# Softmax sums taken from ones beside v in the attention pass, rejoined by DMA, with one more pipeline slot

## The chip, the cores and the metric

The kernel runs on one core of a Trainium2 chip. The metric is device time in microseconds (us) of one execution, of which the profiler's span is a part. PE is TensorE, DVE is VectorE, ACT is ScalarE, POOL is GpSimd. SP is SyncE: it computes nothing, it issues every DMA of this kernel from one in-order queue.

## What is computed

64 independent samples, each a matrix x of 128 tokens by 256 features in float32, pass through three attention layers (16 heads of 16 features) and an MLP. Cut to what matters:

```python
# layer 0: cross attention from x to ctx; layer 1: self attention; layer 2: cross attention from x to ctx
q, k, v = ...projections of the (modulated) layer norm of x, or of ctx, 128 x 256 each...
s = q @ k.T / 4                 # per head, 128 x 128
attn = softmax(s, axis=-1)
out = attn @ v                  # per head, 128 x 16
x = x + (gate *) (out @ Wp + bp)
# at the end: x = x + gate * (gelu(modulated_layernorm(x) @ fc1 + b1) @ fc2 + b2)
```

## The kernel before, in words

Everything is hand-placed: each engine has its own instruction list, and semaphores join them. Time is cut into **slots** that exist only as the order of the code; `for slot in range(SLOTS)` runs on every engine, and in each slot an engine issues what its tasks of that slot say. A new sample starts every three slots (`STEP = 3`). The tasks of one layer of one sample are:

- `task_b`: PE projects q and k (`project_kq`, L705) and v (`project_v`, L713). ACT copies q and k out of PSUM (`kq_copy`, L459), DVE adds the bias to v (`v_copy`, L599), and SP spreads q and k over padded tiles `qp` and `kp` with two DMAs each (`pad_q` L317 and L318, `pad_k` L324 and L325), then writes a row of ones into `kp` (L327).
- `task_c`, a slot later: PE computes scores in the one large PSUM tile `ps_x` (`scores`, L690), DVE takes the negated row maximum (`row_max`, L547), PE transposes it (`transpose_max`, L739), DVE copies it (`max_copy`, L555), and SP writes it into `qp` with four DMAs (`pad_max`, L333).
- `task_d`, a slot later: PE computes the scores again, transposed and with the maximum subtracted through the extra row (`scores_transposed`, L732), ACT exponentiates them in two halves into `prob` (`exps`, L467), and PE multiplies by v (`attend`, L772) and by a matrix of ones (L777), which gives the softmax sums next to the results in `Y1`.
- `task_a`, a slot later: DVE inverts the sums and multiplies (`divide`, L538 and L541), PE projects (`project_out`, L720), DVE adds the residual and takes the statistics (`residual`, L568 to L577), POOL gives 1/sqrt (L393), DVE normalizes (`normalize`, L583), PE transposes (`transpose_x`, L761).

Layer l of a sample starts four slots after layer l - 1. Beside the three layers of three samples, each slot holds one of three extras, so slots come in three kinds, named here by them:

- **slot X** (slot number 1 modulo 3): the first MLP matrix product, two halves (`fc1`, L793), and the gelu on ACT.
- **slot Y** (2 modulo 3): the second (`fc2`, L803), and on DVE `finish` (L607, L610), which waits for all of it.
- **slot Z** (0 modulo 3): the transposes of the next sample's inputs (`transpose_inputs` L747, `transpose_context` L755), and their copies on ACT.

PE's order in a slot is scores, k and q, out, v, first half of the extra, transposed scores, transposed maximum, second half, transpose of x, attend. Scores of the next slot use the same `ps_x` as the exponentials of this one, and need the padded `qp` and `kp` that SP's DMAs of this slot fill.

## Time and profile before

| what | value |
|---|---|
| runs | 2173.83, 2175.32, 2175.4 us; median 2175.32 |
| the profiled execution | 2175.67 us, of which 2173.5 us are the span of the trace |
| PE, DVE, ACT, POOL busy | 95%, 68%, 49%, 16% of the span |
| granted TensorE clock, mean | 0.982 of 2.4 GHz |

The profiled execution is 0.35 us above the median of the runs. Its span is 2.2 us shorter than its own time. Busy shares are means over the whole span; the three kinds of slot have different limits, so the rows further down are taken slot by slot.

### The profile page before, as it was taken

The page shows a single profiled execution, that of the slowest core. Times are in us where ns is not written, and L with a number is a line of the kernel's source. Part 1 is how long each engine was busy: PE and PEld are TensorE (multiplying, and loading weights), DVE is VectorE, ACT ScalarE, POOL GpSimd, SP SyncE. Part 2 cuts the span into 40 slices and gives each one's busy share as a digit, 9 for nine tenths or more (in the row PEclk, how much of TensorE's full clock was granted, in tenths as well). Part 3 has the DMA queues.
Part 4 walks back from the last instruction along what each step waited for, and adds up shares of the span by engine and source line. Part 5 has one row for each costly group of instructions (what it writes and reads, how often), then busy time and mean ns, then how long its engine had stood idle before and what let it go on. Part 6 is the DMA issues. An engine that isn't in the chain of part 4 may idle for free.

```text
span 2173.5 us, 67362 instructions
## 1 busy us (share of the span) xinstructions
PE 2069.3 (95%) x27146; PEld 1725.7 (79%) x27146; DVE 1481.9 (68%) x2648; ACT 1070.5 (49%) x2305; POOL 350.3 (16%) x587
## 2 busy tenths in 40 slices
PE   4689999999999999999999999999999999999987
PEld 3578888888888888888888888888888888888875
DVE  1377777777777777776777777777677777777652
ACT  0235545555554554555555555455555555545533
POOL 0111111111111111111111111111111111111100
PEclk9699999999999999999999999999999999999998
DMA  5222222222223223222222322322222222232210
GB/s 191 65 82 78 75 83 78 71 82 78 80 73 87 77 75 84 78 70 83 78 71 83 85 77 76 85 78 71 83 78 73 80 85 77 74 87 78 61 45 18
DMA packets 247442, 170.12 MB, mean 78 GB/s; under 512 B 20704, under 2 KB 236960, under 8 KB 247008
## 3 DMA queue, kind: packets, MB, share of 16 engines
q1 hardware_dynamic: 247136, 165.81, 27.0%
q8 instruction: 220, 3.60, 0.7%
q14 instruction: 86, 0.70, 0.1%
HBM read 59.56 MB, written 8.65 MB: 31 GB/s over the span
## 4 chain that ended last, share of the span: by engine, by line
PE 89%; ACT 4%; issue 3%; DVE 3%; DMA 1%; SPq 0%; POOL 0%; ACTq 0%; DVEq 0%; POOLq 0%
PE ps_y L705 17%; PE ps_y L793 11%; PE ps_y L803 10%; PE ps_x L732 10%; PE ps_y L772 8%; PE ps_y L720 8%; PE ps_y L777 8%; PE ps_y L713 7%; PE ps_x L690 5%; ACT prob L467 3%; PE ps_y L761 1%; PE ps_y L747 1%; PE ps_y L739 1%; DVE rsum L538 1%; PE ps_x L649 1%
## 5 line engine op out<-in xcount | busy, mean ns | idle before, releaser
L467 ACT ACTIVATE prob<-ps_x 128x1024 f32<-128x1024 f32 x384 | 372.3, 1021 | 534.4 <-PE ps_x L732 534.4
L538 DVE RECIPROCAL rsum<-ps_y 128x256 f32<-128x256 f32 x192 | 337.5, 1758 | 331.8 <-PE ps_y L777 331.8
L547 DVE TENSOR_REDUCE nm<-ps_x 128x16 f32<-128x2048 f32 x192 | 438.3, 2283 | 14.1 <-PE ps_x L690 14.1
L459 ACT ACTIVATE q<-ps_y,cols 128x128 f32<-128x128 f32 x384 | 120.0, 363 | 474.8 <-PE ps_y L705 474.8
L393 POOL TENSOR_TENSOR rstd<-ve,eps_pow 128x1 f32<-128x1 f32 x192 | 104.3, 543 | 1444.8 <-DVE ve L577 1444.8
L793 PE MATMUL ps_y<-mlpT,w_fc 128*128 128x128 f32 x2048 | 256.6, 280 | 0.9 <-ACT mlpT L420 0.9
L793 PEld LDWEIGHTS ps_y<-mlpT,w_fc 128*128 128x128 f32 x2048 | 250.9, 197 | 4.8 <-ACT mlpT L420 1.3
L803 PE MATMUL ps_y<-w_fc,hT 128*128 128x256 f32 x1024 | 243.3, 381 | 2.5 <-ACT hT L476 2.5
L772 PE MATMUL ps_y<-prob,v 128*32 128x128 f32 x6144 | 222.5, 278 | 11.0 <-ACT prob L467 2.5
L732 PE MATMUL ps_x<-qp,kp 17*128 17x128 f32 x6144 | 227.8, 285 | 4.5 <-DMA qp<-nmT 1.8
L732 PEld LDWEIGHTS ps_x<-qp,kp 17*128 17x128 f32 x6144 | 193.0, 188 | 45.9 <-issue 38.6
L705 PE MATMUL ps_y<-xT,w_q 128*128 128x128 f32 x1536 | 225.4, 291 | 1.8 <-ACT cT L420 1.3
L803 PEld LDWEIGHTS ps_y<-w_fc,hT 128*128 128x128 f32 x1024 | 191.0, 192 | 26.3 <-ACT hT L476 2.8
L720 PE MATMUL ps_y<-w_o,oT 128*128 128x256 f32 x768 | 204.4, 389 | 7.3 <-DVE oT L541 7.1
L705 PEld LDWEIGHTS ps_y<-xT,w_q 128*128 128x128 f32 x1536 | 188.6, 194 | 17.6 <-issue 2.7
L777 PE MATMUL ps_y<-prob,consts 128*32 128x256 f32 x3072 | 202.5, 381 | 0.0
L772 PEld LDWEIGHTS ps_y<-prob,v 128*32 128x32 f32 x6144 | 153.3, 110 | 61.2 <-issue 34.8
L690 PEld LDWEIGHTS ps_x<-kp,qp 16*128 16x128 f32 x3072 | 103.7, 189 | 89.9 <-issue 89.9
L720 PEld LDWEIGHTS ps_y<-w_o,oT 128*128 128x128 f32 x768 | 130.8, 190 | 18.8 <-DVE oT L541 8.9
L476 ACT ACTIVATE hT<-ps_y,cols 128x128 f32<-128x128 f32 x512 | 139.2, 383 | 8.7 <-PE ps_y L793 7.9
L690 PE MATMUL ps_x<-kp,qp 16*128 16x128 f32 x3072 | 130.6, 287 | 11.3 <-issue 6.6
L777 PEld LDWEIGHTS ps_y<-prob,consts 128*32 128x32 f32 x3072 | 96.8, 111 | 33.3 <-issue 0.8
(78 smaller groups left out, 2607.4 us busy)
## 6 DMA issues: line engine op xcount, KB each, us to landing
gate<-gates_scratch SPq DMA_DIRECT2D x64, 512.0 KB, 3.9
qp<-q SPq DMA_DIRECT2D x192, 128.0 KB, 2.3
kp<-k SPq DMA_DIRECT2D x192, 128.0 KB, 2.3
qp<-q SPq DMA_DIRECT2D x192, 112.0 KB, 2.4
kp<-k SPq DMA_DIRECT2D x192, 112.0 KB, 2.4
qp<-nmT SPq DMA_DIRECT2D x768, 2.0 KB
x_in<-in_x SPq DMA_DIRECT2D x64, 128.0 KB, 2.1
c_in<-in_ctx SPq DMA_DIRECT2D x64, 128.0 KB, 2.2
```

The lines of the kernel that those rows point to most:

```text
L467: nc.scalar.activation(prob[:, :, 2 * t:2 * t + 2, :], x_of[:, :, 2 * t:2 * t + 2, :], ACT.Exp, scale=SCALE).then_inc(done[l], 1)
L538: nc.vector.reciprocal(flat(rsum[:, :, :]), Y1[:, D:2 * D]).then_inc(sum_inverted[l], 1)
L547: nc.vector.tensor_reduce(nm[slot % 2][:, :].rearrange("p (c g) -> p g c", g=G), x_of, AX.X, ALU.max, negate=True).then_inc(max_done[l], 1)
L690: last_op = nc.tensor.matmul(x_of[:, g, c, :], qp[l][r, c, :], kp[l][r, c, :], start=True, stop=True)
L705: last_op = nc.tensor.matmul(Y0[:, c0 + m * P:c0 + (m + 1) * P], w[:, t, m * P:(m + 1) * P], tile[:, t, :], start=t == 0, stop=t == KT - 1)
L713: last_op = nc.tensor.matmul(Y2[:, 0:D], src[:, t, :], w_v[l][:, t, :], start=t == 0, stop=t == KT - 1)
L720: last_op = nc.tensor.matmul(Y3[:, 0:D], oT[slot % 2][:, t, :], w_o[l][:, t, :], start=t == 0, stop=t == KT - 1)
L732: last_op = nc.tensor.matmul(x_of[:, g, c, :], kp[l][r, c, :].bitcast(F32), qp[l][r, c, :].bitcast(F32), start=True, stop=True)
L772: nc.tensor.matmul(Y1[32 * g:32 * g + 32, t * P:(t + 1) * P], v[l][:, 4 * t + g, 2 * e:2 * e + 2, :], prob[:, g, 2 * t + e, :], start=e == ...
L777: last_op = nc.tensor.matmul(Y1[32 * g:32 * g + 32, D:2 * D], ones_of[:, e, :], prob[:, g, e::2, :], start=e == 0, stop=e == 1)
L793: last_op = nc.tensor.matmul(dst[:, j * P:(j + 1) * P], w_fc1[:, t, m * P:(m + 1) * P], mlpT[:, t, :], start=t == 0, stop=t == KT - 1)
L803: last_op = nc.tensor.matmul(Y0[:, 0:D], hT[:, m, :], w_fc2[:, m, :], start=m == 0, stop=m == MT - 1)
```

## The change

- The weight tile `v` now holds, for each head, 16 columns of v interleaved with 16 columns of ones, so that one matmul of `attend` gives the results in the even rows of the output and the sums in the odd rows. The separate pass over the ones matrix (L777) is gone. `attend` still has 16 matmuls of the same shape. Heads of one parity land in columns 0 to 255 of `Y1`, of the other in columns 256 to 511. The rows of the output projection's weights are permuted on the host to fit.
- Results and sums of one head now lie in neighbouring partitions. In the following slot (new `task_n`) ACT copies `Y1` twice, into `att` and into `o_sum` (`attention_copy`, 128x512 each), and SP moves half of the rows from `att` to `o_sum` one partition over (`move_attention`, two DMAs of 64 rows of 1 KB).
- `divide` takes both operands from `o_sum`, and stands at the end of DVE's slot `task_n` instead of at the beginning of `task_a`. A layer takes five slots instead of four (`PERIOD = 5`), and the program 207 slots instead of 204. The rings `xb` and `gate` get one more buffer, since six samples are in flight.
- The row maximum is no longer transposed by PE and copied: DVE transposes it in 32x32 blocks (`transpose_max`), SP stores the result in DRAM (`store_max`, 16 KB), and the four DMAs of `pad_max` read it from there in pieces of 128 B.
- Orders change: PE runs the transposed scores right after the output projection, SP issues `move_attention`, the ones, and `store_max` ahead of the pads of q and k, DVE's `normalize` goes before `v_copy`, and ACT takes both halves of the gelu together. The modulated copy of layer 0 moves from DVE to ACT, the plain one of layer 1 from ACT to DVE.

```diff
-SLOTS = STEP * (B - 1) + 15
+PERIOD = 5
+SLOTS = STEP * (B - 1) + 18
...
-        n, off = divmod(slot - first - 4 * l, STEP)
+        n, off = divmod(slot - first - PERIOD * l, STEP)
...
+def task_n(slot):
+    return layered(4, slot)
+
+
 def task_a(slot):
-    return layered(4, slot)
+    return layered(5, slot)
...
-        v = ring(3, "v", [P, 8, 4, HD])
+        v = ring(3, "v", [P, H, HD, 2])
...
+            def store_max(slot, n, l):
+                sp.wait_ge(mt_ready[l], n + 1)
...
+                sp.dma_start(max_dram[slot % 2], nmT[slot % 2][:, :]).then_inc(m_stored[l], 16)
...
+                    sp.dma_start(qp[l][HD:P:32, c, :].bitcast(F32).rearrange("p (k i) -> p k i", k=4),
+                                 max_dram[slot % 2].rearrange("(k c g) i -> c g k i", k=4, g=G)[c]).then_inc(m_padded[l], 16)
+
+            def move_attention(slot, n, l):
+
+                src, dst = att[slot % 2], o_sum[slot % 2]
+                sp.wait_ge(att_copied[l], n + 1)
+                sp.dma_start(dst[0:P:2, 1, :], src[1:P:2, 0, :]).then_inc(o_moved[l], 16)
+                sp.dma_start(dst[1:P:2, 0, :], src[0:P:2, 1, :]).then_inc(o_moved[l], 16)
...
+            def attention_copy(slot, n, l):
+                act.wait_ge(att_done[l], n + 1)
...
+                nc.scalar.copy(flat(att[slot % 2][:, :, :]), Y1[:, :])
+                nc.scalar.copy(flat(o_sum[slot % 2][:, :, :]), Y1[:, :]).then_inc(att_copied[l], 1)
...
             def divide(slot, n, l):
-                dve.wait_ge(att_done[l], n + 1)
-                nc.vector.reciprocal(flat(rsum[:, :, :]), Y1[:, D:2 * D]).then_inc(sum_inverted[l], 1)
+                o_and_sum = o_sum[(slot - 1) % 2]
+                dve.wait_ge(o_moved[l], 32 * (n + 1))
+                dve.wait_ge(att_copied[l], n + 1)
+                nc.vector.reciprocal(flat(rsum[:, :, :]), o_and_sum[:, 1, :]).then_inc(sum_inverted[l], 1)
...
                     for e in range(2):
                         for g in range(G):
-                            nc.tensor.matmul(Y1[32 * g:32 * g + 32, t * P:(t + 1) * P],
-                                             v[l][:, 4 * t + g, 2 * e:2 * e + 2, :], prob[:, g, 2 * t + e, :],
-                                             start=e == 0, stop=e == 1)
-                for e in range(2):
-                    for g in range(G):
-                        last_op = nc.tensor.matmul(Y1[32 * g:32 * g + 32, D:2 * D], ones_of[:, e, :],
-                                                   prob[:, g, e::2, :], start=e == 0, stop=e == 1)
+                            c0 = e * D + t * P
+                            last_op = nc.tensor.matmul(Y1[32 * g:32 * g + 32, c0:c0 + P], flat(v[l][:, 8 * t + 2 * g + e, :, :]),
+                                                       prob[:, g, 2 * t + e, :], start=True, stop=True)
```

On DVE, from `finish` at the end of a slot Y into the following slot Z. Before, the statement behind it is `divide` too, but it belongs to slot Z and waits for PE's attend at the end of Y:

```order
L531 TENSOR_SCALAR in_hn<-x_in,in_mv,in_rstd 128x256 [waits t0_done,in_rstd_ready]
L533 TENSOR_SCALAR in_hn<-c_in,in_mv,in_rstd 128x256
L607 TENSOR_TENSOR tmp_y<-ps_y,gate 128x256 [waits xb_ready2,fc2_done]
L610 TENSOR_TENSOR y<-tmp_y,xb 128x256 [waits y_stored1,y_gated]
L538 RECIPROCAL rsum<-ps_y 128x256 [waits att_done2]
L541 TENSOR_TENSOR oT<-ps_y,rsum 128x256 [waits o_proj0,sum_inverted2]
L547 TENSOR_REDUCE nm<-ps_x 128x4x4 [waits mt_done2,s_done1]
L571 TENSOR_TENSOR xres<-ps_y,xb 128x256 [waits xb_ready0,xb_ready1,o_proj2]
```

```order
L573 TENSOR_SCALAR in_hn<-x_in,in_mv,in_rstd 128x256 [waits t0_done,in_rstd_ready]
L575 TENSOR_SCALAR in_hn<-c_in,in_mv,in_rstd 128x256
L645 TENSOR_TENSOR tmp_y<-ps_y,gate 128x256 [waits xb_ready2,fc2_done]
L648 TENSOR_TENSOR y<-tmp_y,xb 128x256 [waits y_stored1,y_gated]
L582 RECIPROCAL rsum<-o_sum 128x256 [waits att_copied2,o_moved2]
L585 TENSOR_TENSOR oT<-o_sum,rsum 128x256 [waits o_proj1,sum_inverted2]
L590 TENSOR_REDUCE nm<-ps_x 128x4x4 [waits s_done2]
L599 STREAM_TRANSPOSE nmT<-nm 128x32 [waits m_stored1,max_done2]
L615 TENSOR_TENSOR xres<-ps_y,xb 128x256 [waits xb_ready1,o_proj2]
```

The division now waits for the moved rows of an attention that ended a slot earlier, but it still stands between `finish` and the row maximum, and the transpose stands behind the maximum.

On SP, from the store of a sample's result to the last pad of the maximum, which is slot Z:

```order
L344 DMA out_x<-y 128x256 [waits y_ready]
L339 DMA gate<-gates_scratch 128x1024 [waits xb_ready2,y_gated]
L317 DMA qp<-q_1 128x2x128 [waits st_done2,q_copied2]
L318 DMA qp<-q_1 112x2x128
L324 DMA kp<-k_1 128x2x128 [waits st_done2,k_copied2]
L325 DMA kp<-k_1 112x2x128
L327 DMA kp<-ones_row 4x512 [waits k_padded2]
L333 DMA qp<-nmT 4x128 [waits q_padded1,mt_copied1]
L333 DMA qp<-nmT 4x128 x3
```

```order
L370 DMA out_x<-y 128x256 [waits y_ready]
L359 DMA o_sum<-att 64x256 [waits att_copied1]
L360 DMA o_sum<-att 64x256
L339 DMA kp<-ones_row 4x512 [waits k_padded2]
L365 DMA gate<-gates_scratch 128x1024 [waits xb_ready2,y_gated]
L346 DMA max_scratch<-nmT 128x32 [waits m_padded1,mt_ready2]
L327 DMA qp<-q_0 128x2x128 [waits st_done1,q_copied1]
L328 DMA qp<-q_0 112x2x128
L334 DMA kp<-k_0 128x2x128 [waits st_done1,k_copied1]
L335 DMA kp<-k_0 112x2x128
L352 DMA qp<-max_scratch 4x4x32 [waits q_padded2,m_stored2]
L352 DMA qp<-max_scratch 4x4x32 x3
```

Ahead of the four pads of q and k there are now two moves, the ones and the store of the maximum, and that store waits for DVE's transpose (`mt_ready`).

## Rows read from the trace of the kernel before

**Rows 1.** The page: chain of work that ended last, by engine

```profile
PE 89%; ACT 4%; issue 3%; DVE 3%; DMA 1%; SPq 0%; POOL 0%; ACTq 0%; DVEq 0%; POOLq 0%
```

**Rows 2.** Busy times in one slot Y, one Z, one X: stretch, length, engines, PEclk

```profile
1064.21:1075.41 11.20, 11.20 (x144) 9.32 (x143) 8.44 (x15) 6.14 (x14) 2.00 (x3) 1.00 0.18 48
1075.41:1084.88 9.47, 9.04 (x133) 7.02 (x133) 6.43 (x10) 4.64 (x12) 1.27 (x2) 1.00 0.44 124
1084.88:1096.19 11.31, 11.31 (x159) 10.05 (x159) 8.15 (x16) 5.94 (x14) 2.18 (x4) 1.00 0.26 72
```

**Rows 3.** Chain of work in slots Y and Z: start us, us, piece

```profile
1064.21 0.60 PE ps_x L690 x16
...
1066.79 0.89 PE ps_y L720 x4
...
1071.38 0.21 PE ps_y L739
1071.59 1.73 PE ps_y L803 x8
...
1073.54 1.01 PE ps_y L772 x32
1074.55 0.86 PE ps_y L777 x16
1075.41 0.60 PE ps_x L690 x16
...
1080.18 1.18 PE ps_x L732 x32
```

**Rows 4.** Timeline of DVE, slots Y and Z: start us, us, line, operation, [idle before]

```profile
1073.35 0.42 DVE L607 TENSOR_TENSOR tmp_y<-ps_y,gate 128x256 f32<-128x256 f32 x1 [0.81 <-PE ps_y L803]
...
1075.48 1.76 DVE L538 RECIPROCAL rsum<-ps_y 128x256 f32<-128x256 f32 x1 [1.24 <-PE ps_y L777]
...
1077.61 2.28 DVE L547 TENSOR_REDUCE nm<-ps_x 128x16 f32<-128x2048 f32 x1
1079.81 0.41 DVE L571 TENSOR_TENSOR xres<-ps_y,xb 128x256 f32<-128x256 f32 x1
...
1081.75 0.41 DVE L583 TENSOR_SCALAR hn<-xres,mv,rstd 128x256 f32<-128x256 f32 x1 [0.31 <-POOL rstd L393]
```

**Rows 5.** Groups by shape: busy us, mean ns of one, idle before

```profile
L467 ACT ACTIVATE prob<-ps_x 128x1024 f32<-128x1024 f32 x384 | 372.3, 1021 | 534.4 <-PE ps_x L732 534.4
...
L555 DVE COPY nmT<-ps_y 16x128 f32<-16x128 f32 x192 | 53.1, 276 | 66.0 <-PE ps_y L739 66.0
...
L436 ACT COPY crT<-ps_y 128x256 f32<-128x256 f32 x64 | 25.7, 402 | 0.0
```

**Rows 6.** Timeline of SP's queue, slots Y and Z: start us, us of issuing

```profile
1075.50 0.44 SPq L344 DMA_DIRECT2D out_x<-y  x1
...
1078.67 0.68 SPq L317 DMA_DIRECT2D qp<-q  x1
...
1083.26 0.58 SPq L327 DMA_DIRECT2D kp<-ones_row  x1
1083.95 2.50 SPq L333 DMA_DIRECT2D qp<-nmT  x4
```

**Rows 7.** DMA issues: count, KB each, median us from issue to landing

```profile
out_x<-y SPq DMA_DIRECT2D x64, 128.0 KB, 1.8
```

**Rows 8.** Busy times near the end, where PE waits: columns as in rows 2

```profile
2073.40:2079.80 6.40, 4.39 (x70) 3.01 (x71) 3.78 (x5) 1.93 (x4) 0.73 (x1) 0.95 0.09 23
2079.80:2083.20 3.40, 3.40 (x21) 3.28 (x23) 2.39 (x6) 0.00 (x0) 0.62 (x2) 0.59 0.00 0
```

**Rows 9.** Chain of work: first projection, start of slot 13, end of slot 189

```profile
48.24 3.67 PE ps_y L705 x16
...
156.97 0.59 PE ps_x L690 x16
...
2044.22 0.60 PE ps_x L690 x16
```

More of the change, by code:

```diff
@@ L354, in _ @@
                     load_inputs(n + 2)
+                if task_c(slot):
+                    store_max(slot, *task_c(slot))
                 if task_b(slot):
@@ L370, in _ @@
             for l in range(LAYERS):
-                nc.gpsimd.memset(v[l][:], 0.0).then_inc(modtab_ready, 1)
+                nc.gpsimd.memset(v[l][:], 1.0).then_inc(modtab_ready, 1)
+            for j in range(2):
+                nc.gpsimd.memset(nm[j][:, :], 0.0).then_inc(modtab_ready, 1)
             pool.wait_ge(cond_loaded, N_COND)
@@ L443, in transposed_copy @@
                     xt_free(slot)
-                if l == 1:
-                    last_op = nc.scalar.copy(flat(xT[slot % 2][:, :, :]), Y3[:, D:2 * D])
-                else:
-                    for t in range(KT):
-                        last_op = modulate(mlpT, Y3[:, D + t * P:D + (t + 1) * P], n, M_SCFF, M_SHFF, t)
+                dst, sc, sh = (mlpT, M_SCFF, M_SHFF) if l == 2 else (xT[slot % 2], M_SCSA, M_SHSA)
+                for t in range(KT):
+                    last_op = modulate(dst, Y3[:, D + t * P:D + (t + 1) * P], n, sc, sh, t)
                 last_op.then_inc(t_copied[l], 1)
@@ L488, in _ @@
                     gelu(task_fc1(slot), 0)
-                if task_a(slot) and task_a(slot)[1] != 0:
+                    gelu(task_fc1(slot), 1)
+                if task_a(slot) and task_a(slot)[1] != 1:
                     transposed_copy(slot, *task_a(slot))
-                if task_fc1(slot) is not None:
-                    gelu(task_fc1(slot), 1)
         @block.vector
@@ L634, in _ @@
                     finish(task_fc2(slot))
+                if task_n(slot):
+                    divide(slot, *task_n(slot))
         @block.tensor
@@ L734, in scores_transposed @@
                 last_op.then_inc(st_done[l], 1)
-            def transpose_max(slot, n, l):
-                pe.wait_ge(max_done[l], n + 1)
-                after_task(pe, o_ready, last(task_d, slot - 1))
-                nc.tensor.transpose(Y1[0:H, 0:P], nm[slot % 2][:, :], ident).then_inc(mt_done[l], 1)
             def transpose_inputs(slot, n):
@@ L813, in _ @@
                     project_out(slot, *task_a(slot))
+                if task_d(slot):
+                    scores_transposed(slot, *task_d(slot))
+                if task_i(slot) is not None:
+                    transpose_inputs(slot, task_i(slot))
                 if task_b(slot):
@@ L831, in _, with output_rows @@
                     fc2(slot, task_fc2(slot), 1)
[L832 to L833 removed]
                 if task_d(slot):
                     attend(slot, *task_d(slot))
[L838 removed]
+def output_rows():
     import numpy as np
[L841 to L846 removed]
+    return np.arange(D).reshape(KT, G, 2, HD).transpose(0, 1, 3, 2).reshape(-1)
 def kernel(**inputs):
```

149 lines of the change are left out of this document (70 added, 79 removed).

## The prediction

> **What bounds the kernel now.** I read the page's chain first: 89% of what ended last is PE work [rows 1]. Then the busy times of three neighbouring slots [rows 2]: Y takes 11.20 us and PE is busy for all of it, X 11.31 us and the same, Z 9.47 us with PE busy 9.04. Their sum, 31.98 us, is the period per sample; DVE is busy 8.44 + 6.43 + 8.15 = 23.02 us of it, ACT 16.72. So PE is the bound nearly everywhere, and DVE's 72% leaves room on average only. The chain of work inside slot Y [rows 3] gives PE's order with offsets, which I write from here on as T (the start of a slot's scores) plus so much: the output projection begins at T+2.58 and ends at T+3.47, and the sums over the ones take the last 0.86 us.
>
> The ends of the pipeline matter too. From the first projection at 48.24 us to the start of slot 13 at 156.97, twelve slots take 108.7 us; slots 13 to 189 take 1887.3 us, which is 59 periods of 31.99; after 2044.22 us 14 slots and 129.3 us remain to 2173.5 [rows 9].
>
> **What is taken from PE.** The sums, 0.86 us a slot, and the transposed maximum, 0.21 us [rows 3]: 1.07 us a slot, 3.21 a period. The attend itself keeps its 16 matmuls of the same shape: 1.01 us as before. Y becomes 11.20 - 1.07 = 10.13 us, X 10.24, and Z, of which PE's work is 9.04, would have about 8. If PE stayed the bound everywhere the period would be 31.55 - 3.21, about 28.3 us. I don't think that all of it arrives, because of slot Z.
>
> **What is added beside PE.** ACT copies 128x512 twice a slot. No such row exists; 128x256 takes 402 ns and 128x1024 takes 1021 [rows 5], so between them about 0.6 us each, 1.2 a slot, bounds 0.8 and 2.0. ACT goes from 16.7 to some 20.4 us of a period of 30: hidden. But what follows starts later: the copies end at about T+1.3, then SP can issue the two moves. An issue of a full pad with many rows takes 0.68 us, a plain 128-row store 0.44 [rows 6]; I take 0.65 each, bounds 0.44 and 0.68 for one. The moves land by about T+5, and the division stands behind `v_copy`, which ends after T+6: hidden. The reciprocal and the product keep their cost, 2.13 us from the start of the one to the start of the row maximum behind it [rows 4].
>
> DVE's transpose of 128x32 has no row. The nearest is the small copy, 0.28 us [rows 5]; I take that, with bounds of 0.1 and 0.6, since it is one small instruction. It takes the place of that copy, so DVE's load stays the same. Where it sits now counts: SP waits for it before the pads of q and k.
>
> **SP's queue and the pads.** In slot Z before, SP starts the first pad at 1078.67, which is T+3.26, and k is in place when the ones go out at 1083.26: 4.6 us from the first pad's issue to the last one's landing [rows 6]. Now the store of the maximum is ahead. Scores end at T+0.60, the row maximum takes 2.28 us [rows 4], the transpose 0.28, with the semaphores T+3.3; the store's issue is 0.44 to 0.6 us, say 0.5 [rows 6]. Pads start at T+3.8 at the earliest, and k is in place at T+8.45. In Y and X, which last over 10.1 us, this is hidden. In X there is more ahead: ACT comes late out of Z (exponentials, four input copies, the context copy and two modulated copies all lie behind each other) and so the copies end at T+2.1, then 1.3 us of moves, 0.6 of ones, 0.8 of input loads, 0.5 of store: pads from T+5.3, k in place at T+9.9. That is just under 10.24; the landing time scatters, so I give X 10.3 us.
>
> The maximum's way through DRAM: the store to DRAM of a result lands 1.8 us after issue [rows 7]. The Trainium skill (DMA: Bandwidth & Descriptors, in the part on the fixed cost) puts about 2.0 us on every DMA and calls HBM the heaviest target; the trace has the store to DRAM below the 4.6 us group of SBUF pads, and with the page's 2.0 the sum would not change. It is hidden by the four pads that SP issues meanwhile (2.8 us). The four small DMAs then take 2.2 to 2.5 us of issue [rows 6], so in Z the last of them lands near T+12.5, and the transposed scores that need it start at T+9.9+3.47 = T+13.4: hidden with about a microsecond to spare.
>
> **Slot Z, where I see the new wait.** In Y, DVE's `finish` waits for the second half of fc2, which ends 1.01 us before the end of the shortened slot (only attend is behind it, since the transpose of x moved ahead). Before, fc2 ended at 1073.32 (1071.59 + 1.73), `finish` began at 1073.35 and took 0.9 us [rows 3, 4]. The division stands right behind: with T of slot Z as zero, fc2 ends at -1.01, `finish` at -0.1, the division hands over at +2.03, semaphores included +2.1. So the row maximum runs from T+2.1 to T+4.4 although its scores were there at T+0.6. Before it was the same 2.2 us late (start 1077.61, T = 1075.41 [rows 3, 4]), but then nothing urgent hung on it: the transposed scores stood at T+4.8 (1080.18 [rows 3]) and the pads of q and k did not wait for it. Now both do:
> - PE: the transposed scores could start at T+3.47 and start at T+4.5; 1.0 us of idle. Then the residual starts when DVE has transposed, at T+4.8, and the normalized x is ready 2.35 us later (1079.81 to 1082.16 [rows 4]), T+7.1; transpose, `v_copy`, transposed context, attend: PE is through at T+8.8.
> - SP: the transposed maximum is there at T+4.75, store issued by T+5.25, k in place 4.6 us later: T+9.85. The next slot's scores wait for it.
>
> So Z lasts 9.9 us instead of the 9.47 of before, set by the chain fc2, `finish`, division, row maximum, transpose, store, four pads. It takes back about 2 us of the 3.2. The period is 10.13 + 9.9 + 10.3 = 30.3 us.
>
> **Fill and drain.** Slots 1 to 15 now fill the pipe and slots 190 to 206 drain it. There waits, not PE, set the pace. Per layer, the way of one sample gets longer by the copies (1.2), the moves (1.3 of issue, some 2.3 of landing as half a pad group), the DRAM hop (about 1.8), less the sums at the slow clock and the copied maximum (about 2): some 4.5 us. Three layers: 13.5. The fill becomes 108.7 + 13 = 121 us (a little of it is PE-bound and gets shorter), the drain 129.3 + 10 = 139.
>
> **The sum.** 48.3 + 121 + 58 periods x 30.3 (1757.4) + 139 = 2066 us of span. The profiled execution lies 2.2 us above its span and 0.35 above the median, so 2068 us, 4.9% below 2175.32.
>
> **Rivals.**
> 1. *The wait in Z is shorter than I think, or something covers it.* The row maximum's lateness is certain from the order, the landing of the pads is not. With k in place no later than PE's own chain in Z (T+8.8) and X at 10.24 the period is 29.2, the time about 2004; with no wait at all 28.3, about 1950. For it: pads that go out back to back could land sooner. Against: 4.6 us was measured on just this group. Chance 0.25.
> 2. *SP's queue becomes the bound and the kernel gets slower.* Place: X and Z, where k is in place with nothing to spare. What SP does before the pads in those slots goes one to one into both. Break-even is a period of (2173.5 - 308) / 58 = 32.2 us, 1.9 above my sum, so 0.95 us more in each of the two slots: moves that issue in 1.1 instead of 0.65 us, for instance, or pads that queue behind the gate's 512 KB, which SP now issues with less time ahead of them. At +1.1 us each the period is 32.5 and the time 2196. One milder grade of it (half of that, 2100 to 2165) I give 0.13, the slower one 0.07.
> 3. *TensorE's clock falls.* In a stretch near the end PE was busy 4.39 of 6.40 us, and in the next 3.40 us the granted clock was 0.59 on average, mostly 1.2 GHz [rows 8]. In Z it would be busy some 7.7 of 9.9. The first projection, at the low clock, took 3.67 us [rows 9], against 1.98 in Y (2.58 less the 0.60 of scores [rows 3]). One such fall a period costs 1.7 to 2.5 us: 32 to 32.8, and 2165 to 2210 us. Against: Z's idle comes in pieces of at most 1.1 us with dense work between. The Trainium skill (TensorE: Matmul & The Clock Gate, rules for authors) warns of long idle gaps between bursts, and by it these pieces would cost nothing. Chance 0.05.
> 4. *No change*: all that PE loses comes back as waits, a period of 32. Chance 0.02.
>
> **How the numbers follow.** My own case has 0.48, with 2035 to 2095 around 2068 (X and Z each up to half a microsecond off). What a measurement of this kernel can tell from no change is about 0.2%, 4 us. Faster by more: 0.48 + 0.25 + 0.13 and a little of the clock case, less what the mild queue case leaves at the edge: 0.85. Same 0.03, slower 0.12. The range leaves out the slower cases and the no-wait end of rival 1: 1990 to 2150.
>
> **What would show it.** The sums' group and PE's transpose of the maximum are gone, and PE's busy time per period is near 28.3 us. In Z, PE waits about 1.0 us for DVE's row maximum before the transposed scores, and the longest wait is at the scores of slot X, on the DMA into `kp`, some 1 us. SP shows the store of the maximum about 1.4 us later in Z than in Y. DVE shows no wait before the reciprocal for the moved rows. Wrong would be: a reciprocal that waits for the moves, waits on `kp` in Y, a granted clock below 1.00 in the middle, a 128x512 copy above 1 us, or a maximum that comes too late through DRAM.

## The result: 1.6% faster, where 4.9% was forecast

| | before | changed |
|---|---|---|
| median of 4 runs on one chip, us | 2174.57 (2173.65 to 2175.4) | 2139.01 (2134.09 to 2144.46) |
| profiled execution and its span, us | 2175.67, 2173.5 | 2134.09, 2132.3 |
| PE, DVE, ACT busy | 95%, 68%, 49% | 89%, 69%, 61% |
| mean granted clock | 0.982 | 0.969 |

The ratio is 0.9837, with a 95% interval of 0.981 to 0.9865: 35.6 us gained, of 107 forecast. The direction is right and the time lies inside the range, but the size is a third of what was said. One run in this document, of E1 below, fell in a slower state at 2253.8 us and is left out of E1's row (with it the median there is 2222.4).

The page's chain by engine, changed kernel, answers to [rows 1]. PE lost 19 points of it, and DVE, waits and DMA hold them:

```profile
PE 70%; DVE 16%; issue 6%; DMA 4%; SPq 2%; ACT 1%; POOL 0%; DVEq 0%; ACTq 0%; POOLq 0%
```

Next the groups by shape (busy us, mean ns of one | idle before it), against [rows 5]. The two copies of ACT cost 602 and 613 ns, DVE's transpose 211, and the reciprocal never once waits for the moved rows:

```profile
L508 ACT COPY att<-ps_y 128x512 f32<-128x512 f32 x192 | 115.7, 602 | 122.4 <-PE ps_y L803 122.2
L509 ACT COPY o_sum<-ps_y 128x512 f32<-128x512 f32 x192 | 117.8, 613 | 0.0
L599 DVE STREAM_TRANSPOSE nmT<-nm 128x32 f32<-128x32 f32 x192 | 40.6, 211 | 6.6
L582 DVE RECIPROCAL rsum<-o_sum 128x256 f32<-128x256 f32 x192 | 334.6, 1743 | 0.0
```

In the changed kernel's lines L726 is the scores, L741 the projections of k and q, L756 the output projection, L768 the transposed scores, L749 the projection of v, L829 fc2, L803 the attend; on DVE L645 and L648 are `finish`, L582 and L585 the division, L590 the row maximum. The busy times of one X, Y and Z (columns as in [rows 2]):

```profile
1043.36:1053.72 10.36, 10.36 (x142) 9.36 (x142) 8.32 (x17) 7.81 (x19) 2.17 (x4) 1.00 0.34 91
1053.72:1064.01 10.29, 10.29 (x126) 8.67 (x126) 6.03 (x13) 6.31 (x12) 1.26 (x2) 1.00 0.25 66
1064.01:1074.03 10.02, 7.74 (x114) 6.33 (x114) 8.42 (x12) 6.51 (x16) 2.00 (x3) 1.00 0.44 132
```

X and Y are PE throughout. The row of X begins 0.12 us behind the start of its scores (1043.24); from scores to scores X takes 10.41 us and Y 10.29, each 0.90 shorter than before. Z is 0.55 us longer than before, although PE has 1.3 us less to do in it. The chain of waits of this Z (start us, us, piece; T = 1064.01) answers to [rows 3] and shows the path that was forecast:

```profile
1061.27 1.74 PE ps_y L829 x8
...
1063.04 0.43 DVE tmp_y L645
...
1063.84 1.76 DVE rsum L582
...
1065.96 2.29 DVE nm L590
...
1068.50 1.17 PE ps_x L768 x32
...
1072.09 1.01 PE ps_y L803 x32
1073.10 0.93 issue
1074.03 0.67 PE ps_x L726 x16
```

SP's queue in the same Z (start us, us of issuing), against [rows 6]:

```profile
1067.08 0.37 SPq L365 DMA_DIRECT2D gate<-gates_scratch  x1
1068.52 0.33 SPq L346 DMA_DIRECT2D max_scratch<-nmT  x1
1068.94 0.66 SPq L327 DMA_DIRECT2D qp<-q  x1
1069.65 0.68 SPq L328 DMA_DIRECT2D qp<-q  x1
1070.42 1.09 SPq L334 DMA_DIRECT2D kp<-k  x1
1071.56 0.66 SPq L335 DMA_DIRECT2D kp<-k  x1
```

The row maximum ends at T+4.24, the store starts at T+4.51, the last pad is issued at T+7.55 and, 2.4 us later, lands at T+9.95; the next scores start at T+10.02.

**Where the time is.** With the starts of slots from the chain (slots 16 and 190 of the changed kernel at 177.36 and 1976.79 us, 58 periods apart), the spans fall apart like this:

| us | before [rows 9] | changed | forecast |
|---|---|---|---|
| to the steady part | 156.9 | 177.4 | 169.3 |
| steady part | 1887.2 (59 x 31.99) | 1799.4 (58 x 31.02) | 1757.4 (58 x 30.3) |
| after it | 129.4 | 155.5 | 139 |
| span | 2173.5 | 2132.3 | 2066 |

The steady part gained 87.8 us and the two ends gave back 46.6. Against the forecast 42 us are missing in the steady part and 25 at the ends. The mean slots are X 10.64, Y 10.29 and Z 10.09, where 10.3, 10.13 and 9.9 were forecast. X is 10.41 at the median, but 7 of its 58 take 12.0 or 12.1. Here is a Z and the X behind it:

```profile
598.63:609.13 10.50, 7.81 (x116) 6.39 (x113) 8.49 (x12) 6.93 (x17) 2.00 (x3) 1.00 0.44 128
609.13:621.17 12.04, 12.04 (x138) 11.05 (x139) 8.28 (x16) 6.96 (x17) 2.18 (x4) 0.86 0.29 79
```

PE is busy for the whole of this X, at a mean granted clock of 0.86, so for a part of it at 1.2 GHz. In front of its scores PE had been idle for 1.35 us in one piece.

### The profile page after: what moved, and what is told of

It reads as the page before. It is cut to its first block, busy times and chain, and to the rows that moved or that the text cites. A ratio compares the mean times of both kernels' runs of the same rounds, so it can differ in the third digit from the quotient of the medians.

```text
span 2132.3 us, 61851 instructions
## 1 busy us (share of the span) xinstructions
PE 1892.9 (89%) x23882; PEld 1620.3 (76%) x23882; DVE 1462.7 (69%) x2584; ACT 1295.2 (61%) x2751; POOL 350.3 (16%) x589
## 4 chain that ended last, share of the span: by engine, by line
PE 70%; DVE 16%; issue 6%; DMA 4%; SPq 2%; ACT 1%; POOL 0%; DVEq 0%; ACTq 0%; POOLq 0%
PE ps_y L741 13%; PE ps_y L819 11%; PE ps_y L829 10%; PE ps_x L768 9%; PE ps_y L749 8%; DVE nm L590 7%; PE ps_y L756 5%; DVE rsum L582 5%; PE ps_y L803 5%; PE ps_x L726 4%; DMA qp<-q 4%; PE ps_y L792 1%; DVE tmp_y L645 1%; PE ps_y L778 1%; PE ps_y L786 1%
## 5 line engine op out<-in xcount | busy, mean ns | idle before, releaser
L590 DVE TENSOR_REDUCE nm<-ps_x 128x16 f32<-128x2048 f32 x192 | 439.7, 2290 | 133.7 <-PE ps_x L726 133.7
L582 DVE RECIPROCAL rsum<-o_sum 128x256 f32<-128x256 f32 x192 | 334.6, 1743 | 0.0
L768 PEld LDWEIGHTS ps_x<-qp,kp 17*128 17x128 f32 x6144 | 195.9, 191 | 142.6 <-issue 142.3
L768 PE MATMUL ps_x<-qp,kp 17*128 17x128 f32 x6144 | 231.2, 288 | 75.4 <-DVE nm L590 65.8
L829 PE MATMUL ps_y<-w_fc,hT 128*128 128x256 f32 x1024 | 241.7, 379 | 1.9 <-ACT hT L517 1.5
L741 PE MATMUL ps_y<-xT,w_q 128*128 128x128 f32 x1536 | 228.9, 293 | 2.6 <-ACT cT L454 1.7
L756 PE MATMUL ps_y<-w_o,oT 128*128 128x256 f32 x768 | 205.9, 392 | 8.2 <-DVE oT L585 8.2
L803 PE MATMUL ps_y<-prob,v 128*32 128x128 f32 x6144 | 209.2, 277 | 0.3 <-ACT prob L499 0.3
L829 PEld LDWEIGHTS ps_y<-w_fc,hT 128*128 128x128 f32 x1024 | 189.6, 190 | 25.9 <-ACT hT L517 1.9
L741 PEld LDWEIGHTS ps_y<-xT,w_q 128*128 128x128 f32 x1536 | 191.4, 196 | 17.7 <-ACT cT L454 2.3
L726 PE MATMUL ps_x<-kp,qp 16*128 16x128 f32 x3072 | 130.1, 286 | 81.5 <-issue 57.7
L726 PEld LDWEIGHTS ps_x<-kp,qp 16*128 16x128 f32 x3072 | 105.3, 188 | 123.7 <-issue 99.3
L508 ACT COPY att<-ps_y 128x512 f32<-128x512 f32 x192 | 115.7, 602 | 122.4 <-PE ps_y L803 122.2
L803 PEld LDWEIGHTS ps_y<-prob,v 128*32 128x32 f32 x6144 | 157.0, 110 | 40.4 <-issue 32.3
L517 ACT ACTIVATE hT<-ps_y,cols 128x128 f32<-128x128 f32 x512 | 146.0, 368 | 36.2 <-PE ps_y L819 35.5
L627 DVE TENSOR_SCALAR hn<-xres,mv,rstd 128x256 f32<-128x256 f32 x192 | 79.1, 412 | 126.4 <-POOL rstd L427 126.4
L645 DVE TENSOR_TENSOR tmp_y<-ps_y,gate 128x256 f32<-128x256 f32 x64 | 27.2, 424 | 186.0 <-PE ps_y L829 186.0
```

Of the source, the lines that this page charges most:

```text
L517: last_op = nc.scalar.activation(hT[:, m, :], src[:, j * P:(j + 1) * P], ACT.Gelu_apprx_tanh, bias=cols[:, FC1B + m:FC1B + m + 1])
L582: nc.vector.reciprocal(flat(rsum[:, :, :]), o_and_sum[:, 1, :]).then_inc(sum_inverted[l], 1)
L590: nc.vector.tensor_reduce(nm[slot % 2][:, 0:H].rearrange("p (c g) -> p g c", g=G), x_of, AX.X, ALU.max, negate=True).then_inc(max_done[l], 1)
L726: last_op = nc.tensor.matmul(x_of[:, g, c, :], qp[l][r, c, :], kp[l][r, c, :], start=True, stop=True)
L741: last_op = nc.tensor.matmul(Y0[:, c0 + m * P:c0 + (m + 1) * P], w[:, t, m * P:(m + 1) * P], tile[:, t, :], start=t == 0, stop=t == KT - 1)
L756: last_op = nc.tensor.matmul(Y3[:, 0:D], oT[(slot - 1) % 2][:, t, :], w_o[l][:, t, :], start=t == 0, stop=t == KT - 1)
```

## Experiments

Each was compared with the kernel before on the same chip; the figures are medians, with the 95% interval of the ratio. The chip is not the same for all of them: the medians of the kernel before lie between 2170.9 and 2175.4 us, so differences of a few us between two rows say nothing. "Long X" counts the X slots over 11.5 us among 58, in the profiled execution; such a slot has a stretch at 1.2 GHz in it.

| | median us (range) | ratio | period | X, Z mean | long X |
|---|---|---|---|---|---|
| changed | 2139.0 (2134.1 to 2144.5) | 0.984 [0.981, 0.987] | 31.02 | 10.64, 10.09 | 7 |
| E1 | 2217.0 (2206.4 to 2227.9) | 1.019 [1.015, 1.024] | 32.36 | 11.92, 10.14 | 38 |
| E2 | 2228.0 (2215.6 to 2246.5) | 1.025 [1.020, 1.031] | 32.49 | 11.59, 10.51 | 30 |
| E3 | 2255.6 (2251.6 to 2266.1) | 1.038 [1.035, 1.041] | 33.2 | 12.59, 10.28 | 50 |
| E4 | 2079.0 (2076.5 to 2081.7) | 0.956 [0.954, 0.958] | 30.54 | 10.67, 8.75 | 1 |
| E5 | 2137.5 (2134.2 to 2138.6) | 0.984 [0.982, 0.985] | 31.03 | 10.61, 10.13 | 6 |
| E6 | 2068.6 (2053.4 to 2073.2) | 0.950 [0.946, 0.954] | 30.06 | 10.79, 8.97 | 11 |
| E7 | 2062.2 (2056.6 to 2071.4) | 0.950 [0.947, 0.953] | 30.04 | 10.76, 8.99 | 9 |
| E8 | 2115.0 (2114.0 to 2118.3) | 0.974 [0.972, 0.975] | 30.72 | 10.41, 10.02 | 0 |
| E9 | 2061.0 (2059.7 to 2061.5) | 0.948 [0.947, 0.950] | 29.82 | 10.42, 9.11 | 0 |
| E10 | 2071.5 (2060.3 to 2088.0) | 0.954 [0.949, 0.959] | 29.94 | 10.70, 8.94 | 8 |
| E11 | 2186.2 (2185.7 to 2186.6) | 1.006 [1.004, 1.007] | 32.08 | 11.31, 9.58 | 0 |
| E12 | 2153.4 (2148.9 to 2156.0) | 0.990 [0.988, 0.992] | 31.3 | 10.72, 10.29 | 10 |
| E13 | 2127.1 (2125.2 to 2139.5) | 0.980 [0.976, 0.983] | 30.86 | 10.59, 9.98 | 5 |
| E14 | 2141.9 (2136.7 to 2148.5) | 0.985 [0.983, 0.987] | 31.08 | 10.50, 10.29 | 2 |

### E1: the changed kernel with the division ahead of `finish`

```diff
-                if task_fc2(slot) is not None:
-                    finish(task_fc2(slot))
                 if task_n(slot):
                     divide(slot, *task_n(slot))
+                if task_fc2(slot) is not None:
+                    finish(task_fc2(slot))
```

> The changed kernel with one order changed: on DVE the division stands ahead of finish instead of behind it. Theory (order): in slot Z the row maximum starts at the slot's start plus 0.7 us instead of 1.95, PE no longer waits for it, and the pads go out about 1.3 us sooner. Slot Z falls from a mean of 10.1 us to 8.5-8.7, X and Y stay at 10.4 and 10.3, the mid-run falls of TensorE's clock become fewer, the drain gets 5 to 15 us shorter. Time 2015 to 2050 us, about 5% under the changed kernel. Rival (transfers): Z is set by how late the pads of q and k land under SP's traffic, whatever DVE does; then Z loses at most 0.4 us and the time stays above 2105.

A miss, 167 us above the range: the kernel became slower than before the change, and what came is the rival (Z is set by the landing of the pads). The row maximum does move, to T+0.72. PE's timeline at the end of a Z and the start of an X (start us, us; in brackets the idle time before):

```profile
239.08 1.08 PE L803 MATMUL ps_y<-prob,v 128*32 128x128 f32 x32
242.01 1.12 PE L726 MATMUL ps_x<-kp,qp 16*128 16x128 f32 x16 [1.85 <-issue]
243.06 2.08 PE L741 MATMUL ps_y<-xT,w_q 128*128 128x128 f32 x8
```

and SP's in that Z (T = 232.12):

```profile
235.25 0.38 SPq L365 DMA_DIRECT2D gate<-gates_scratch  x1
235.74 0.38 SPq L346 DMA_DIRECT2D max_scratch<-nmT  x1
236.21 0.65 SPq L327 DMA_DIRECT2D qp<-q  x1
...
238.36 0.66 SPq L335 DMA_DIRECT2D kp<-k  x1
```

Two things happen. First, the last pad is issued at T+6.24, 1.31 us sooner than in the changed kernel, but the pads now go out right behind the gate's 512 KB. The view of L335's instructions gives its time from issue to landing, of the changed kernel in the Z above and of this one:

```profile
DMA to landing us min/median/max: 2.4/2.4/2.4
```
```profile
DMA to landing us min/median/max: 3.6/3.6/3.6
```

So it lands at T+9.84, where it was T+9.95: Z has gained nothing from an earlier maximum. Second, PE's idle time, which was 1.05 us ahead of the transposed scores and 0.93 ahead of the next, is now one piece, and behind it the projections take 2.08 us where they take 1.16 in a normal X. The stretches of this Z and X:

```profile
232.12:242.01 9.89, 7.87 (x117) 6.29 (x114) 6.62 (x10) 7.42 (x17) 2.00 (x3) 0.99 0.45 135
242.01:255.55 13.54, 13.54 (x142) 12.05 (x142) 8.29 (x16) 6.53 (x16) 2.18 (x4) 0.76 0.25 69
```

### E2: the changed kernel with the maximum stored behind the pads of q and k

```diff
-                if task_c(slot):
-                    store_max(slot, *task_c(slot))
                 if task_b(slot):
                     pad_q(slot, *task_b(slot))
                     pad_k(slot, *task_b(slot))
+                if task_c(slot):
+                    store_max(slot, *task_c(slot))
```

> The changed kernel with one order changed on SP: the store of the maximum goes out behind the four pads of q and k, so the pads no longer wait for DVE's transpose. Theory (order): Z is then set by PE's own chain behind the late row maximum, which ended 9.1 us after the slot's start; Z falls from 10.1 to 9.1-9.3 us, X and Y stay; the maximum comes about 1.5 us later, near the edge of what the next slot's transposed scores allow. Time 2075 to 2100 us. Rival (transfers): the pads are the bound by themselves, and this does as much as the order on DVE or more: under 2060. Rival (DRAM hop too long): PE waits for the maximum in X and the time is not below 2130.

A miss for the theory. The second rival was right in direction (PE waits for the stored maximum 34 times, 22.5 us in all), but the first place is SP. `pad_max` now stands directly behind the store whose landing it needs, and holds the whole queue (what SP waited for: us in all, times, longest; and its queue in a Z):

```profile
SPq L352 <- DMA max_scratch<-nmT: 360.9, 192, 4.0
```
```profile
1046.88 1.22 SPq L346 DMA_DIRECT2D max_scratch<-nmT  x1
1050.11 2.29 SPq L352 DMA_DIRECT2D qp<-max_scratch  x4
```

SP waits 1.9 us a slot. The four pads between the store and its reading had been the cover of the way through DRAM. That wait is not the length of the slots, though: the period is 1.47 us longer than in the changed kernel, 0.95 of it in X, where 30 of 58 slots are long, and 0.42 in Z. In Z the pads no longer wait for the maximum and go out 0.47 us behind the gate's load, as in E1 (1043.51 and 1043.98 in the Z shown), and L335 lands 4.2 us after its issue at the median, against 2.4 in the changed kernel. So E2 holds two effects and does not separate them.

### E3: E1 and E2 together

Both edits above in one kernel.

> Both orders changed: division ahead of finish on DVE, store of the maximum behind the pads on SP. Theory (order): PE's chain in Z ends at 8.0 us, the pads land at about 8.2; but the maximum is stored as late as with the second change alone, and the transposed scores of X may wait some 0.5 us. So within 15 us of the first change alone: 2010 to 2050. Rival: if the pads are what counts, another 30 us below the first alone.

Also a miss, with the highest price of all: two edits that were to free SP and DVE add up in the wrong direction (period 33.2, 50 long X, mean clock 0.916). It says nothing on the forecast path that E1 and E2 don't.

### E4: the kernel before, without the sums

```diff
-                for e in range(2):
-                    for g in range(G):
-                        last_op = nc.tensor.matmul(Y1[32 * g:32 * g + 32, D:2 * D], ones_of[:, e, :],
-                                                   prob[:, g, e::2, :], start=e == 0, stop=e == 1)
...
-                nc.vector.reciprocal(flat(rsum[:, :, :]), Y1[:, D:2 * D])
+                nc.vector.reciprocal(flat(rsum[:, :, :]), Y1[:, 0:D])
```

> The kernel before without the softmax sums: the eight matmuls over the ones matrix are left out, and the reciprocal reads the results in their place, so the division is by wrong values. It measures what taking the sums from PE is worth when nothing is put in their place, in 204 slots. Theory: each slot loses the 0.86 us (X 10.45, Y 10.33, Z 8.6), 59 periods lose 2.58 us each and the ends some 20 more: 1995 to 2015 us. Rival (PE is not the bound that the chain says, another engine follows closely): above 2060.

Missed by 64 us, and on the side of its rival (another engine follows closely); yet worth 96 us against before, nearly three times what the whole change kept. What of it did not arrive is in Y, which fell from 11.19 to 11.13 only. The chain there (L732 transposed scores, L467 exponentials, L476 gelu, L705 projections):

```profile
1074.68 1.15 PE ps_x L732 x32
...
1076.77 1.02 ACT prob L467
...
1077.81 1.28 ACT L476
...
1079.37 0.88 ACT hT L476 x3
1080.25 0.14 issue
1080.39 2.02 PE ps_y L705 x16
```

and PE's wait for it in all (us, times, longest):

```profile
PE ps_y L705 <- ACT hT L476: 48.4, 61, 1.4
```

PE waits for ACT's gelu of the slot before, and between the exponentials and the gelu stand 1.28 us of L476 without an operand: an ACT_TABLE_LOAD, of which this trace has 64 on that line, each of 1283 ns. The changed kernel's order of ACT does not have this wait: its Y is 10.29.

### E5: the changed kernel with gate and inputs loaded behind the pads

```diff
-                if single(3, slot) is not None:
-                    load_gate(single(3, slot))
...
                 if task_c(slot):
                     pad_max(slot, *task_c(slot))
+                if single(3, slot) is not None:
+                    load_gate(single(3, slot))
```
(and the loads of the inputs in the same way)

> The changed kernel with the gate's load (512 KB, slot Z) and the inputs' loads (256 KB, slot X) issued behind the pads instead of ahead of them; nothing else. New theory (traffic): in Z the pads of q land late because they are queued behind the gate's packets, which since the change are issued only 1.8 us ahead of them; without them in front the pads land 2.4 us after issue always. Z falls from a mean of 10.05 to 9.6 us (its fastest before), X loses its scatter (10.45 to 10.41) and the clock falls in X go away: 2095 to 2110 us. If the old theory (DVE's order alone) were enough, nothing changes: 2130 to 2145.

A miss: no difference, as its alternative said. In the changed kernel SP waits from 1067.45 to 1068.52 for the maximum, so the gate's issue is 1.86 us ahead of the first pad's, and the last pad lands in 2.4 us with the gate where it was.

### E6 and E7: E5 with the division first; and the gate alone moved

E6 is E5 with E1's edit; E7 leaves the inputs where they were.

> Loads behind the pads, and the division ahead of finish on DVE. Theory (traffic, then order): with the gate out of the way the earlier row maximum pays: pads are issued at the slot's start plus 4.1 us in Z and land at 8.6; Z 8.6 us, X 10.4, Y 10.3, period 29.3 instead of 31.0; PE idles 0.6 us in front of X's scores, too little for the clock to fall. 2025 to 2045 us. Rival (the order of the division harms by itself, through the clock): not below 2130, with X at 12 us in many periods.

> As the one before, but only the gate's load goes behind the pads; the inputs' loads stay ahead of them in slot X. If the gate is what holds Z up: within 25 us of the kernel before it, X somewhat above 10.4 at times. If all loads count alike: halfway back to the kernel with the division first alone, 2100 to 2150.

E6 comes 24 us above its expectation and E7 within 7 of E6. Z falls from 10.1 to 9.0 us, which neither edit does alone: DVE's order (E1: Z 10.14) and the gate (E5: 10.13) hide each other. X still has 9 and 11 long ones.

### E8 and E9: work added to PE in slot Z

Matmuls of constant tiles into `ps_x`, read by nobody, behind the attend of Z: four of them (about 2 us in the trace) in E1's kernel, two (1.1 us) in E7's.

```diff
+            def filler(slot):
+                for j in range(4):
+                    nc.tensor.matmul(ps_x[:, 0:D], w_o[0][:, 0, 0:P], w_v[0][:, 0, :], start=True, stop=True)
...
                 if task_d(slot):
                     attend(slot, *task_d(slot))
+                if slot % 3 == 0 and task_a(slot) and task_d(slot):
+                    filler(slot)
```

> The kernel with the division ahead of finish and the loads where the change has them (2222 us), plus four matmuls of constants at the end of PE's slot Z, whose results nobody reads: 1.7 us of added work where PE waits 1.85 us for the pads anyway. Theory (clock): in that kernel X takes 12 to 13.6 us in many periods because PE sits idle in one piece in front of it and the granted clock falls to 1.2 GHz; with the idle piece filled the clock stays, X goes back to 10.4 us, Z stays about 10.1, the period is 30.8: 2120 to 2145 us, some 85 us faster by more work. Rival (X is long because its own pads or maximum come late, the clock only follows): no gain, 2210 or more.

> The kernel with the gate's load behind the pads and the division ahead of finish (2062 us), plus two such matmuls, 0.9 us, at the end of PE's slot Z. PE idles there between 0.3 and 2 us. Theory (clock): the falls in X (9 of 58 periods, about 2.2 us each, so 20 us) go; in the periods in which Z would have been shortest (8.3 us) it gets up to 0.6 us longer, some 10 us in all. 2040 to 2065 us. Rival: the filler costs and saves nothing, 2070 to 2090.

E9 is a hit. E8 lies 5 us below its range, on the side of its theory, and excludes the rival. E8 and E1 differ in useless work alone, and E8 is 102 us faster. The same Z and X as shown for E1:

```profile
232.86:243.15 10.29, 9.79 (x124) 7.72 (x121) 6.62 (x10) 7.49 (x17) 2.00 (x3) 1.00 0.43 130
243.15:253.56 10.41, 10.41 (x139) 9.42 (x140) 8.28 (x16) 6.42 (x15) 2.18 (x4) 1.00 0.33 90
```

This Z is 0.4 us longer than in E1, but the X behind it is 10.41 instead of 13.54, at clock 1.00. So the long X slots are the clock, and PE's idle time in front is what brings them on, though not each time: in E1 a long X follows all 13 idle pieces over 2.4 us, but 18 X slots behind 1.3 to 2.4 us stay at 10.41. E9 is the best of all, 5.2% below before, its four runs within 1.8 us. A period of it:

```profile
1036.94:1045.97 9.03, 8.86 (x121) 6.93 (x118) 6.62 (x10) 6.57 (x16) 2.00 (x3) 1.00 0.32 89
1045.97:1056.37 10.40, 10.40 (x139) 9.41 (x138) 8.28 (x16) 7.34 (x17) 2.18 (x4) 1.00 0.47 141
1056.37:1066.67 10.30, 10.30 (x128) 8.68 (x124) 8.03 (x14) 6.39 (x12) 1.27 (x2) 1.00 0.25 65
```

Its mean period of 29.82 is close to rival 1 of the prediction, 29.2.

### E10: E1 with the gate loaded at the head of SP's slot

```diff
-                if single(3, slot) is not None:
-                    load_gate(single(3, slot))
...
+                if single(3, slot) is not None:
+                    load_gate(single(3, slot))
                 if task_n(slot):
                     move_attention(slot - 1, *task_n(slot))
```

> The division ahead of finish, and the gate's load issued at the head of SP's slot Z, ahead of the moves, where the kernel before has it, instead of behind the pads. Theory (traffic): what counts is that its packets are gone when the pads are issued 3.7 us later; so Z as with the load behind the pads (9.0 us), but the gate now ends when the pads start, so a little scatter more: 2060 to 2100 us. Rival (any gate in Z ahead of the pads holds them up): above 2150.

A hit: Z 8.94. Behind the pads (E7) and at the head of the slot (E10) are equally good for the gate's load; directly ahead of the pads (E1) is not.

### E11: the kernel before with one empty slot more per layer

```diff
-SLOTS = STEP * (B - 1) + 15
+SLOTS = STEP * (B - 1) + 18
...
-        n, off = divmod(slot - first - 4 * l, STEP)
+        n, off = divmod(slot - first - 5 * l, STEP)
```
(with one buffer more for `xb` and `gate`, and buffers of its own for the modulated input, so that nothing else waits)

> The kernel before with one empty slot added to each layer (five slots a layer, 207 in all, the rings of xb and gate one longer, buffers of xT kept apart), and none of the other edits: no task stands in the added slot. It measures what the deeper pipeline costs by itself. Theory (ends): the period stays 32.0 us and the three more slots are paid in full at the ends, 27 to 34 us more than before: 2200 to 2210 us. Rival (my forecast's rule, that only a sample's own way gets longer, and an empty slot adds no work to it): less than 10 us more.

It cost 12 us (10.7 of span), between both expectations. The chain shows the scores of slot 16 and of slot 190:

```profile
177.16 0.60 PE ps_x L692 x16
...
2038.12 0.60 PE ps_x L692 x16
```

Before slot 16 there are 20.2 us more than before, and behind slot 190 16.8 (span 2184.2), in all 37; in between is one period less, 32 us. The rest of 5 is what the deeper pipe costs, and 6 more come from a steady period that is 0.1 longer. So three slots more per sample do not make the program longer by three slots, but the steady part has a period less and the ends take over its time.

### E12 and E13: whose traffic makes the pads land late

In the changed kernel the second pad of q lands 3.2 us after its issue, before it took 2.4. E12 drops the two moves (and with them the sums' way to the results, so the division takes unmoved rows). E13 stores zeros once at the start in place of a maximum each slot; SP still waits for the transpose, and nothing is subtracted in the exponent.

```diff
-                sp.dma_start(dst[0:P:2, 1, :], src[1:P:2, 0, :]).then_inc(o_moved[l], 16)
-                sp.dma_start(dst[1:P:2, 0, :], src[0:P:2, 1, :]).then_inc(o_moved[l], 16)
```

> The changed kernel without the two DMAs that move half of the rows by one partition; the division then uses unmoved rows, so its results are wrong. It measures what the moves cost. Theory (traffic): they are ahead of the pads of q in every slot, whose second DMA lands 3.3 us after issue instead of the 2.4 of before; without them that falls toward 2.4 to 2.8, Z loses some of its scatter (10.05 to 9.8 us) and the falls of the clock get rarer: 2105 to 2125 us. Rival (the small packets of the store of the maximum do it): no change, 2130 to 2145.

```diff
-                sp.dma_start(max_dram[slot % 2], nmT[slot % 2][:, :]).then_inc(m_stored[l], 16)
```

> The changed kernel without the store of the maximum in each slot: zeros are stored once at the start, and the pads of the maximum read those, so that nothing is subtracted in the exponent; SP still waits for DVE's transpose before the pads of q. It tests whether the store of 128 rows of 128 B right ahead of them makes the pads of q land late (2.8 and 3.3 us after issue instead of 2.3 and 2.4 of before). If so: landings back to 2.3 to 2.5 in slot Y, where no other load is near, Z 0.4 to 0.7 us shorter (pads issued 0.4 sooner too), few falls of the clock: 2090 to 2115 us. If the store has nothing to do with it: landings unchanged, Z 0.4 us shorter, about 2115 to 2130.

The same line of the page's DMA issues (KB each, median us to landing), of the changed kernel, then E12, then E13:

```profile
qp<-q SPq DMA_DIRECT2D x192, 112.0 KB, 3.2
```
```profile
qp<-q SPq DMA_DIRECT2D x192, 112.0 KB, 3.2
```
```profile
qp<-q SPq DMA_DIRECT2D x192, 112.0 KB, 3.4
```

Neither is the cause. E12 lies outside both of its ranges: it is even 14 us slower than the changed kernel, by more long X slots (10) and a longer Z (10.29); why is open. E13 is 12 us faster, as its second alternative said (landings unchanged); its Z is 0.11 us shorter and 5 X are long instead of 7. What E12 and E13 both keep, and no run leaves out, is that the maximum is read back from DRAM; whether that delays the pads was not tested.

### E14: the changed kernel with two filler matmuls

E8's edit with `range(2)`, in the changed kernel.

> The changed kernel plus two matmuls of constants (0.9 us) at the end of PE's slot Z, results unread. It tests the clock's share in the changed kernel itself: 7 of its 58 periods have a slot X of 12 us. Theory (clock): none is left, X is 10.41 everywhere, 11 us less; Z, whose fastest is 9.61 and whose mean is 10.08, goes to 10.0 at least, so 3 to 5 us back: 2125 to 2135 us, with a spread of the runs under 4 us instead of 10. Rival: as without, 2134 to 2144, spread as before.

A miss: the long X slots fall from 7 to 2, but Z's shortest goes from 9.61 to 10.14 us, and nothing is gained. PE's timeline at the end of a Z (T = 1080.28; L809 is the filler) shows why the filler isn't hidden:

```profile
1088.36 1.08 PE L803 MATMUL ps_y<-prob,v 128*32 128x128 f32 x32
1089.37 1.13 PE L809 MATMUL ps_x<-w_v,w_o 128*128 128x256 f32 x4
1090.43 0.67 PE L726 MATMUL ps_x<-kp,qp 16*128 16x128 f32 x16
```

In the changed kernel PE is through with Z's work at T+9.16 and then idles 0.90 us at the median. The filler takes PE to T+10.15, 0.99 us later, so in more than half of the periods it is longer than the idle time that it fills, and in 45 of 58 the next scores follow it with no wait at all. The mean Z is 0.20 us longer, the mean X 0.14 shorter.

## Why the prediction was wrong in size

**Right, and to a few tenths: the path in slot Z.** fc2, `finish`, division, row maximum, transpose, store, four pads. Forecast against trace, as offsets from T: row maximum 2.1 to 4.4 (1.95 to 4.24), transposed scores 4.5 (4.49), PE through at 8.8 (9.09), last pad in place 9.85 (9.95), next slot 9.9 (10.02). The store in Z comes 1.3 us later than in Y (1068.52 is T+4.51; in the Y before it is issued at T+3.21), where 1.4 was said. E6, E7 and E10 take the path away and Z drops by 1.1 us, so it is shown that this path held Z, and that without it the gate's load in front of the pads holds Z just as long (E1). Of the signs of being wrong that the prediction names, one came: a granted clock below 1.00 in the middle.

**Right: the prices of what was added.** Copies 0.60 and 0.61 us (0.6), a move's issue 0.54 and 0.59 (0.65), the store's 0.33 (0.5), DVE's transpose 0.21 (0.28), no wait for the moved rows. The maximum's way through DRAM is hidden as said, but with less to spare: in the Z shown, the store lands 3.7 us after its issue and not 1.8 as in [rows 7], at T+8.2, and the reading of it is issued from 1072.31, T+8.3. In Z, 1.45 us behind the gate's load, the store takes 3.0 us at the median and in Y, without one, 1.4; SP waits for it 13 times in 192, 15.2 us in all. The Trainium skill (DMA: Bandwidth & Descriptors, on the anatomy of one DMA) has about 2.0 us for one DMA, measured on DMAs that GpSimd issues, where here SP does; the moves agree (1.9), this store does not. The prediction set [rows 7]'s 1.8 against 4.6 for the pads, but that was four pads; one lands after 2.2 to 2.8 us.

**Wrong: "Fill and drain", the largest single error, 25 us.** The step took the way of one sample, made it 4.5 us longer per layer, and added that to the ends of before. But the same sum took 58 periods where before had 59. The time of the period that leaves the steady part has to be added to the ends. E11 has the three slots more and no work more, and its ends grow by 37 us. The step allowed 22 for everything. In the changed kernel they grew by 46.6: one period (31), which the step left out, and 15.6 for the deeper pipe, the copies, the moves and the way through DRAM, which is less than the 22 it gave to these.

**Wrong: "Y becomes 10.13 us, X 10.24".** The step took PE's transposed maximum off at its full 0.21 us. In its place behind the transposed scores now stands the projection of v, and there it takes 1.06 us (1058.27 in the chain), against 0.88 where it stands behind the transposes of the inputs (1070.26). In Z the transposes of the inputs, now behind the transposed scores, take 0.59 us in the chain where they took 0.44 before. By these rows what follows the transposed scores pays about 0.2 us, which the small transpose had only been paying for it. Of 1.07 us a slot 0.90 arrived. Y is 10.29 instead of 10.13 and X at its median 10.41 instead of the 10.3 forecast: 0.27 us in 58 periods, 16 us.

**Wrong: rival 3 at 0.05, and as all or nothing.** I priced the clock as one fall in every period. It came in 7 of 58, each time in X, at about 1.6 us each: 11 us. The step's reason, that pieces of at most 1.1 us cost nothing, holds as far as it goes. In the changed kernel none of the 46 X slots with less than 1.2 us of idle PE in front is long, and 7 of the 12 with more are (1.23 to 2.74 us). It is no sharp line: in E7 two of the nine long ones have less, 0.98 and 1.14, and in E2 four of the 30, 0.05 to 0.94. What the step left out is that the idle time scatters with the landing of the pads, so that a median of 0.89 has a tail. In E1, where the median piece is 2.05 us, 38 are long.

**Z's landing.** The mean is 10.09, the shortest 9.61: the scatter that the prediction gave X alone is in Z too, 0.19 us over the forecast, 11 us in all.

So 16 + 11 + 11 in the steady part, 4 of small scatter and rounding, and 25 at the ends are the 66 us between 2066 and 2132.3. The first is read from rows alone: no run puts something else behind the transposed scores. That the long slots are the clock is shown by E8 and E9. That the ends grow by about a period when only the slots are added is shown by E11; how the 15.6 divide is not.

**The rivals.** Rival 1 (no wait in Z) did not happen, but E9 shows that it was to be had: 29.82 and 2061 us. The milder grade of rival 2 (2100 to 2165) holds the measured time, by its number and not by its cause, which is luck: issues were cheaper than forecast, and in X the moves go out at T+1.05 at the median, where T+2.1 was said. Its mention of pads behind the gate came true in E1 and E2, and there as its slower half: 2217 and 2228 us, with the clock's help. The Trainium skill (TensorE: Matmul & The Clock Gate, on the oscillation of the clock in real kernels) warns of idle gaps longer than nearly all that are seen here; by it most of E1's falls should not have come. The trace disagrees: the piece shown for E1 has 1.85 us.

## What to carry to other kernels

When work is taken off the bounding engine, write down for each slot which path is next and how it scatters: the freed time arrives only where that path is shorter, and a mean that just fits loses the tail. Add stages to a pipeline by counting the steady periods that they remove and asking where that work goes. When one cause holds a slot, look for the second that would hold it at the same time (here DVE's order and the gate in front of the pads): undone alone, neither helps, and one of them makes the kernel slower.

## What the hardware showed that was not expected

- About 2 us a period of useless matmuls made a kernel 102 us faster (E1 2217.0, E8 2115.0), because PE no longer sits idle for about 2 us just ahead of dense work. In E9 1.1 us of them do not lower the median noticeably (2062.2 to 2061.0) but take the spread of the runs from 14.7 to 1.8 us.
- The same 112 KB pad (L335 in Z) lands 2.4 us after its issue at the median in the changed kernel, E7 and E10. With 512 KB issued some 3 us ahead of it, the median is 3.4 in E1 and 2.8 in E8.
- A store of 16 KB to DRAM and its reading back is nearly free behind four pads (SP waits 15.2 us for it in 192 slots) and holds SP for 1.9 us a slot without them (360.9 us, E2).
- ACT's change from the exponentials to the gelu takes an ACT_TABLE_LOAD of 1.28 us (E4, 64 times), and in E4 PE waits behind it.
- Open: why the second pad of q lands 0.8 us later than before at the median (E12 and E13 exclude the moves and the stored maximum), and why E12 is slower.
